# Routing of sparse experts reordered in a four-layer graph network

**Profiler page.** The page is one execution under the profiler, slowest core; times in us unless marked ns, Lnnn a source line. Parts: engine busy times, 40 slices in busy tenths (PEclk is TensorE's granted clock), DMA queues, the critical chain, the costliest instruction groups (busy, mean ns, idle before and its releaser), DMA issues.

```text
span 1206.5 us, 20994 instructions
## 1 busy us (share of the span) xinstructions
PE 1078.2 (89%) x7516; PEld 922.7 (76%) x7516; DVE 574.1 (48%) x1778; ACT 413.3 (34%) x985; POOL 221.9 (18%) x202
## 2 busy tenths in 40 slices
PE   9999898989989999877889999767768998999995
PEld 9999476675789899856789999555557778888884
DVE  8998562643654200558652001466764346322223
ACT  1001463544633333248324444165631110222220
POOL 2000030000015200435130002255531010300004
PEclk9999899999998999977879999866659998999998
DMA  6000010000019899300058997100002000877772
GB/s 190 1 1 1 1 36 1 35 0 18 1 36 324 304 329 320 113 0 2 1 195 299 319 317 244 27 1 1 1 1 70 1 1 11 282 264 249 262 272 78
DMA packets 40999, 139.04 MB, mean 115 GB/s; under 512 B 9482, under 2 KB 24074, under 8 KB 29924
## 3 DMA queue, kind: packets, MB, share of 16 engines
q1 hardware_dynamic: 31744, 124.28, 29.3%
q0 software_dynamic: 9184, 13.83, 4.0%
HBM read 125.42 MB, written 12.61 MB: 114 GB/s over the span
## 4 chain that ended last, share of the span: by engine, by line
PE 72%; DVE 14%; issue 4%; POOL 3%; ACT 3%; DMA 2%; POOLq 0%; DVEq 0%; SPq 0%; ACTq 0%
PE PS L944 16%; PE PS L965 12%; PE PS L718 8%; PE PS L682 6%; PE PS L732 6%; PE PS L659 5%; PE PS L667 5%; PE PS L708 3%; POOL VS L563 3%; PE PS L800 2%; DVE WA L1470 2%; PE PS L892 1%; PE PS L854 1%; DMA slot_results<-row_space 1%; PE PS L652 1%
## 5 line engine op out<-in xcount | busy, mean ns | idle before, releaser
L944 PE MATMUL PS<-XB,WA 128*128 128x128 f32 (+1 forms) x1904 | 236.8, 283 | 3.3 <-ACT XB L1235 1.3
L944 PEld LDWEIGHTS PS<-XB,WA 128*128 128x128 f32 (+1 forms) x1904 | 227.9, 190 | 14.8 <-issue 8.0
L965 PE MATMUL PS<-WB,HT 128*128 128x256 f32 x748 | 173.6, 382 | 1.9 <-DVE row_space L1796 1.9
L965 PEld LDWEIGHTS PS<-WB,HT 128*128 128x128 f32 x748 | 136.7, 190 | 23.7 <-issue 7.9
L718 PE MATMUL PS<-ident,WB 125*125 125x125 f32 x600 | 117.4, 337 | 41.8 <-DVE WA L1470 28.4
L718 PEld LDWEIGHTS PS<-ident,WB 125*125 125x125 f32 x600 | 94.5, 231 | 66.1 <-issue 60.5
L1250 ACT ACTIVATE HT<-PS,WA 128x128 f32<-128x128 f32 x272 | 85.0, 364 | 147.0 <-PE PS L944 147.0
L1796 DVE COPY row_space<-PS 128x256 f32<-128x256 f32 x45 | 19.1, 424 | 229.2 <-PE PS L965 229.0
L667 PE MATMUL PS<-ident 128*128 128x128 f32 x880 | 114.5, 294 | 5.0 <-POOL ident L490 2.2
L667 PEld LDWEIGHTS PS<-ident 128*128 128x128 f32 x880 | 112.0, 210 | 6.1 <-POOL ident L490 2.2
L1160 ACT ACTIVATE WB<-WB,nmx 125x625 f32<-125x625 f32 x120 | 97.5, 812 | 54.7 <-PE PS L718 30.6
(11 more groups left out here) (330 smaller groups left out, 1251.1 us busy)
## 6 DMA issues: line engine op xcount, KB each, us to landing
WB<-in_l_w SPq DMA_DIRECT2D x34, 1024.0 KB
WA<-in_l_w SPq DMA_DIRECT2D x17, 1364.0 KB, 6.0
WA<-in_l_w SPq DMA_DIRECT2D x17, 1030.0 KB, 5.1
WA<-in_l_w SPq DMA_DIRECT2D x17, 1028.0 KB, 6.2
WB<-in_l_w SPq DMA_DIRECT2D x17, 640.0 KB
slot_results<-row_space SPq DMA_DIRECT2D x45, 128.0 KB, 5.5
row_space<-slot_rows SPq DMA_DIRECT2D x42, 128.0 KB, 2.1
slot_rows<-KT SPq DMA_DIRECT2D x1, 2176.0 KB, 21.6
```

The source lines that it names most:

```text
L944: last = pe.matmul(HB[j % 2][0:w, k * SLOTS:(k + 1) * SLOTS], WA[s][:, f * n1 + at:f * n1 + at + w], XB[:, s, f, :], start=(f == 0), stop= ...
L965: last = pe.matmul(YB[:, 0:D], HT[0:w, m, 0:SLOTS], WB[s][0:w, m * D:(m + 1) * D], start=(m == 0), stop=(m == len(hid) - 1))
```

**Timings so far.**

| | before |
|---|---|
| time, median of 3 | 1208.86 us (1208.28 to 1209.62) |
| time of the profiled execution | 1208.7 us |
| its span | 1206.5 us |
| TensorE (PE) busy | 1078.2 us, 89% |
| VectorE (DVE) busy | 574.1 us, 48% |
| ScalarE (ACT) busy | 413.3 us, 34% |
| GpSimd (POOL) busy | 221.9 us, 18% |
| chain that ended last: PE, DVE, issue | 72%, 14%, 4% |
| mean granted TensorE clock | 0.919 of full speed |

**Task.**

```python
x = x + L0_gnn(_layernorm(x), edge_index, ...)
xf = _layernorm(x)
gate_logits = xf @ Wg + bg                      # 625 x 8
top_w, top_i = jax.lax.top_k(gate_logits, 2)
top_w = jax.nn.softmax(top_w, axis=-1)
w_dense = jnp.sum(jax.nn.one_hot(top_i, 8) * top_w[..., None], axis=1)
out = jnp.zeros_like(xf)
for e in range(8):
    h = jax.nn.gelu(xf @ W1[e] + b1[e], approximate=False)
    out = out + w_dense[:, e:e + 1] * (h @ W2[e] + b2[e])
x = x + out
```

**Patch.** Routing: the weights (`dense_weights`) come after the selection and, in l3, after the places. Counts of earlier tiles are formed by TensorE from SEL; SEL and its constants are F16. Block numbers come from comparisons and sums. The first block is gathered from the rows themselves (FIRST, two experts' places joined by a minimum) in place of ZH and ZL; the splits come behind. Activation tables are loaded ahead (`load_table`). In l0 the counts' logarithms and turns come ahead of the rows' turn. Turns wait for each normalised tile, and one half of the turned copy goes to VectorE, save for l1f. l1's second normalisation takes its variance from the first. The closing sums go by tile, as does the last store.

```diff
             def turn(name, warm):
                 keep_warm(PS[:, 0, 0:128], warm)
+                for t in range(T):
+                    if t < T - 1:
+                        pe.wait_ge(norm_tile, NORMED[name] + t + 1)
+                    else:
+                        pe.wait_ge(ln_out, OUTS[name] + 1)
+                    turn_tile(t)
...
-                keep_warm(PS[:, 3, 0:128], 12)
+                keep_warm(PS[:, 3, 0:128], 8)
                 pe.wait_ge(selected, q + 1)
-                pe.matmul(G0[0:R, 8:T * 8], ones[:, 0:R], UPTO[:, 0:T - 1, :].rearrange("p t e -> p (t e)"),
-                          start=False, stop=True, skip_group_check=True)
-                pe.matmul(G0[:, 64:72], ones[:, :], UPTO[:, T - 1, :], start=True, stop=True).then_inc(ranked, 1)
+                for t in range(T - 1):
+                    pe.matmul(RANK[:, (t + 1) * EXPERTS:].rearrange("p (t e) -> p t e", e=EXPERTS), ones[:, 0:R],
+                              SEL[:, t, :].unsqueeze(1).broadcast_to([R, T - 1 - t, EXPERTS]),
+                              start=False, stop=(t == T - 2), skip_group_check=True)
+                for t in range(T):
+                    last = pe.matmul(TOTAL, ones[:, :], SEL[:, t, :], start=(t == 0), stop=(t == T - 1),
+                                     skip_group_check=True)
+                last.then_inc(ranked, 1)
...
-                keep_warm(PS[:, 3, 0:128], 20)
+                keep_warm(PS[:, 3, 0:128], 4)
                 pe.wait_ge(wt_done, q + 1 if name != "l3" else 4)
-                pe.wait_ge(blocks_known, q + 1)
...
+                def first_rows():
+                    pe.wait_ge(perm_ready, 3 * q + 1)
+                    for f in range(KC):
+                        for t in range(T):
+                            last = pe.matmul(GB[:, f, SLOTS:2 * SLOTS], source[:, t, f * 128:(f + 1) * 128],
+                                             FIRST[:, t, :], start=(t == 0), stop=(t == T - 1))
+                    last.then_inc(gathered, 1)
...
                     if c == 0:
-                        pe.wait_ge(parts_ready, q + 1)
-                        gather(0, [1])
+                        first_rows()
...
                     if c == 0:
+                        pe.wait_ge(parts_ready, q + 1)
                         gather(1, [0, 1])
...
-            turn(Z, TURN["l0f"], ln_out, OUTS["l0f"] + 1, 30)
+            turn_counts()
+            turn("l0f", 4)
             route(0, TURN["l0f"])
-            turn_counts()
-            sparse_experts("l0")
+            sparse_experts("l0", Z)
...
                 # ScalarE, sparse_experts
+                load_table(ACT.Silu if name == "l3" else ACT.Gelu)
...
-            turned_in(TURN["l0f"], XT)
+            for t in range(T):
+                log_counts(LNC2, t, self_loops, t + 1)
             for t in range(T):
                 act.wait_ge(count_turned, t + 1)
                 act.activation(CT[:, :, t * R:(t + 1) * R], H5[t % 2][0:R, 0:T, 0:R], ACT.Copy).then_inc(ct_copied, 1)
+            turned_in(TURN["l0f"], XT, 1)
+            load_table(ACT.Exp)
             route(0)
-            for t in range(T):
-                log_counts(LNC2, t, self_loops, t + 1)
...
                 # VectorE, route: after the maxima and route_arg
+                for t in range(T):
+                    own.step(v.max_index(I8[:, t, :], M8[:, t, :], LG[:, t, :]))
+                own.wait()
+                own.step(v.tensor_copy(IF[:, :, :], I8[:, :, 0:2]))
+                own.wait()
+                own.step(v.tensor_tensor(OHK[:, :, :, :], iota8[:, :, :].unsqueeze(2).broadcast_to([R, T, 2, EXPERTS]),
+                                         IF[:, :, :].unsqueeze(3).broadcast_to([R, T, 2, EXPERTS]), ALU.is_equal))
+                own.wait()
+                v.tensor_tensor(SEL[:, :, :], OHK[:, :, 0, :], OHK[:, :, 1, :], ALU.add).then_inc(selected, 1)
+                dve.wait_ge(route_exp, {0: 1, 1: 2, 3: 6}[k])
...
                 # VectorE, place_blocks: all of it but the last lines
+                dve.wait_ge(ranked, q + 1)
+                own.step(v.tensor_tensor(FULL[:, :, :], TOTAL.unsqueeze(2).broadcast_to([P, EXPERTS, T]),
+                                         iota_p[:, 0:T].unsqueeze(1).broadcast_to([P, EXPERTS, T]), ALU.is_gt))
+                own.wait()
+                own.step(v.tensor_reduce(NB[:, :], FULL[:, :, :], AX.X, ALU.add))
+                own.wait()
+                own.step(v.tensor_tensor(NBE[:, :, :], NB[:, :].unsqueeze(1).broadcast_to([P, EXPERTS, EXPERTS]),
+                                         lower[:, :, :], ALU.mult))
+                own.wait()
+                own.step(v.tensor_reduce(BASE[:, :], NBE[:, :, :], AX.X, ALU.add))
+                own.wait()
+                own.step(v.tensor_tensor(EOP[:, :, :],
+                                         BASE[:, 1:EXPERTS].unsqueeze(1).broadcast_to([P, BL, EXPERTS - 1]),
+                                         iota_b[:, :].unsqueeze(2).broadcast_to([P, BL, EXPERTS - 1]), ALU.is_le))
+                own.step(v.scalar_tensor_tensor(RK[:, :, :], over_tiles(BASE[0:R, :], EXPERTS), float(SLOTS),
+                                                RANK.rearrange("p (t e) -> p t e", t=T), ALU.mult, ALU.add))
+                own.wait(1)
+                own.step(v.tensor_reduce(EOB[:, :], EOP[:, :, :], AX.X, ALU.add))
+                own.wait(1)
+                own.step(v.tensor_tensor(OHW[:, :, :, :], OHK[:, :, :, :],
+                                         RK[:, :, :].unsqueeze(2).broadcast_to([R, T, 2, EXPERTS]), ALU.mult))
+                own.wait(1)
+                v.tensor_copy(EOU[:, :], EOB[:, :]).then_inc(blocks_known, 1)
+                own.wait()
+                own.step(v.tensor_reduce(POS[:, :, :], OHW[:, :, :, :], AX.X, ALU.add))
+                own.wait()
+                own.step(v.tensor_tensor(POS0[:, :], POS[:, :, 0], POS[:, :, 1], ALU.min))
+                own.step(v.tensor_copy(POSU[:, :, :], POS[:, :, :]))
+                own.step(v.tensor_scalar(POSM[:, :, :], POS[:, :, :], float(LATE * SLOTS - 1), None, ALU.min))
+                own.wait(2)
+                v.tensor_tensor(FIRST, iota_s[0:R, :].unsqueeze(1).broadcast_to([R, T, SLOTS]),
+                                POS0[:, :].unsqueeze(2).broadcast_to([R, T, SLOTS]), ALU.is_equal).then_inc(perm_ready, 1)
...
                 # VectorE, sparse_experts, after the blocks
+                for t in range(3):
+                    rows_of(t)
                 dve.wait_ge(scattered, 2 * (q + 1))
                 for t in range(T):
-                    own.step(v.tensor_tensor(X[:, t, :], X[:, t, :], OUT[t][0:R, :], ALU.add))
-                own.wait()
+                    if t >= 3:
+                        rows_of(t)
+                    late_rows_of(t)
```

More of the change, by code:

```diff
@@ L178, in graph_network @@
         RS = sb("RS", [R, 8])
+        VE2 = sb("VE2", [R, T])
+        RS2 = sb("RS2", [R, T])
         FST = sb("FST", [P, KC, 2, 6])
@@ L192, in graph_network @@
         IF = sb("IF", [R, T, 2])
+        M2 = sb("M2", [R, T, 2])
         E2 = sb("E2", [R, T])
@@ L214, in graph_network @@
         iota_e = sb("iota_e", [P, EXPERTS])
[L215 to L218, removed]
+        before = sb("before", [R, R], F16)
+        ones = sb("ones", [R, P], F16)
+        SEL = sb("SEL", [R, T, EXPERTS], F16)
+        lower = sb("lower", [P, EXPERTS, EXPERTS])
         OHK = sb("OHK", [R, T, 2, EXPERTS])
+        OHW = sb("OHW", [R, T, 2, EXPERTS])
+        FIRST = QT[0:R, :, :].rearrange("p c n -> p (c n)")[:, 0:T * SLOTS].rearrange("p (t s) -> p t s", t=T)
         WDT = sb("WDT", [R, T, INFO], F32R)
         node_of = sb("node_of", [R, T, 1])
-        CNI = sb("CNI", [P, EXPERTS], I32)
+        FULL = sb("FULL", [P, EXPERTS, T])
         NB = sb("NB", [P, EXPERTS])
-        INC = sb("INC", [P, EXPERTS])
+        NBE = sb("NBE", [P, EXPERTS, EXPERTS])
         BASE = sb("BASE", [P, EXPERTS])
@@ L227, in graph_network @@
         POS = sb("POS", [R, T, 2])
+        POS0 = sb("POS0", [R, T])
         EOB = sb("EOB", [P, BL])
         EOU = sb("EOU", [P, BL], U32)
+        EOP = sb("EOP", [P, BL, EXPERTS - 1])
         EOH = sb("EOH", [P, BL, EXPERTS])
@@ L398, in graph_network @@
         DOWN = 1.0e-3
+        NORMED = {k: (T - 1) * i for i, k in enumerate(["l0f", "l1g", "l1f", "l2g", "l2f", "l3g", "l3f"])}
         STAGE = {"l0": 0, "l1": 1, "l3": 2}
@@ L477, in _ @@
             load_blocks("l3", a["l3_w13"], a["l3_w2"])
-            sp.wait_ge(x_ready, 1)
-            sp.dma_start(out, X[:, :, :]).then_inc(out_sent, 16)
-            sp.wait_ge(out_sent, 16)
+            for t in range(T):
+                sp.wait_ge(x_ready, t + 1)
+                sp.dma_start(out[:, t, :], X[:, t, :]).then_inc(out_sent, 16)
+            sp.wait_ge(out_sent, 16 * T)
         @block.gpsimd
@@ L517, in _ @@
             pool.memset(ones[:, :], 1.0).then_inc(route_consts, 1)
```

(160 more changed lines are left out.)

66 lines of the change are left out of this document (13 added, 53 removed).

**After the run.** Change in run time: -3.7%.

The changed kernel took 1165.07 us (median of 4 executions, 1156.46 to 1168.16); the kernel before took 1208.57 us (median of 4) beside it. The ratio is 0.963, with a 95% interval of 0.9606 to 0.9655: 43.5 us less.

What follows compares the result with a forecast made beforehand. TensorE was taken to bound the kernel, except at three sparse expert stages where VectorE's small dependent operations set the time. Routings 24 to 26, closing sums and turns made about 38 us, 3 held back: 1173 us, range 1163 to 1185.

Steps and rivals of the forecast that it cites:

- its terms for the routings: Three expert-stage routings: 9 to 10 in the first, plus 0.5 and 1, then 8 and 7; summed as 24 to 26 us.
- held back 3: Taken off the sum of about 38 us for weights landing later and a lower TensorE clock.
- 12 to 13 us from logits to first block: First routing: 2.3 us to the selection, 3.7 to block numbers, about 6 more; 22.1 before, so 9 to 10 saved.
- l1 and l3 were put at 8 and 7: Second routing like the first without the exponential's wait, 8 us saved; last, warming of 7.41 us shrinks to a fifth, 7.
- a table load off the chain: First routing: taking an activation table load off the first block gives about 1 us.
- The count logarithms moved ahead: First routing: count logarithms placed before the count copies return about 0.5 us.
- Closing sums and the end: Stage ends: sums and statistics of five tiles shrink to one tile's, 2.7 us saved twice, about 3 at the end.
- Turns: A 2.27 us turn on the chain mostly hides behind normalised tiles: about 1.7 at each of four places, 6 to 7.
- The rival, a lower clock for TensorE: Less warming keeps TensorE slow through several blocks per stage, weights still late, everything given back: about 1215 us; slower, chance 0.03.

Runs made afterwards that it cites:

- the kernel with only the order changed: Kernel before, with the first block gathered from unsplit rows once places are known, splits behind it, warming cut to 8 and 4: 1199.97 us, ratio 0.9929.

**Why the prediction was right, and where its sum was off.**

The kernel was forecast to take 1173 us, with 1163 to 1185 as the range; it took 1165.07. The direction and the mechanism were right; the gain was 43.5 us where 36 was forecast. The measured time lies 2 us inside the range, and two of the four executions (1156.46 and 1162.30 us) lie below it. The forecast's sum was also taken low: its terms for the routings (9 to 10, 0.5, 1, 8 and 7) make 25.5 to 26.5, not 24 to 26, and all its terms as written make 38.4 to 41.4, of which it took 38 and held back 3.

**The main cause.** At each of the three sparse expert stages, TensorE's first block has to wait for the later of two things, its weights and its gathered rows, and both hung on one string of small VectorE operations. The change shortened the string up to the weights' request, and took the splits out of the way of the first rows. With only the routings changed, and turns, sums and the last store as before, the kernel took 1176.05 us: 32.0 of the 43.5 us. In the traces, from the logits to the first block's first matmul the three stages took 63.9 us before and 36.7 after.

**Both halves count.** With the shorter string alone (and the tables loaded ahead and the short warming, but not the rest of the change) 15.2 us were gained, with the first block gathered early from the rows themselves alone (and the short warming) 8.6, with both 32.0. And with the whole change but the first block gathered from the split parts, the weights were asked for as early, 5.9 us after the logits in l1, yet the kernel took 1183.73 us, 18.7 more. That both needed each other beyond this is not shown: the kernel with only the order changed kept one wait, for the block numbers ahead of the matmuls that add the experts' bias, that the whole change drops. Where that wait held the first block back, in l0 and l3, both halves together gained 3.7 and 5.4 us more up to the first block's start than the sum of the two; in l1, where it did not, 1.3. Nor were the pieces of the string (softmax behind the selection, counts on TensorE, shorter block numbers) timed one by one; in l0's trace what TensorE needs for the ranks is there 5.45 us sooner after the logits (2.28 against 7.73), and 2.95 us of the 7.73 had been a wait for an exponential.

**The term for the routings was too small.** The forecast took 12 to 13 us from logits to first block, and 24 to 26 us for all. The first number held: 12.2, 11.7 and 12.7 us. But l1 and l3 were put at 8 and 7 and gave 9.4 and 7.9, and in l0 the first block ran 2.2 us shorter besides (12.11 to 9.92), where 1 was forecast for a table load off the chain. That load of 1.28 us stood between the first block's matmuls before, as the chain shows; after, it runs beside the bias matmuls.

```profile
365.39 2.06 PE PS L944 x8
...
367.52 1.28 ACT L1250
...
369.49 2.05 PE PS L944 x16
```

With only the order changed, l0's first block still had the load in it but ran at full clock, and took 11.18 us: 1.26 of the 2.2 us is the load, and 0.93 the clock (0.85 before), for which the forecast had no gain. Up to the second block's result the three routings gave 29.7 us. The count logarithms moved ahead were to return 0.5; a wait of 2.95 us for the exponential is gone, but the stretch up to l0's logits is 0.62 us longer. The Trainium skill, page "ScalarE: Activation LUTs", section "What ACT_TABLE_LOAD costs", gives about 1283 ns for a load, which this trace bears out, and about 1380 ns of drain with it, which it does not: in l0 before, the activation begins 0.01 us after the load's end, so the switch cost 1.28 us on the chain here.

**What made the string short.** Dependent operations of 125 x 5 up to 125 x 80 elements took 0.16 to 0.24 us each in l0 after, so the number of them counts, hardly their size: one comparison of 125 x 80 took 0.24 us where two of 125 x 40 had taken 0.20 each. The Trainium skill, page "VectorE: DVE Perf Modes", section "Rules for kernel authors", says the same for chained operations: keep their count low. The trace agrees.

**Closing sums and the end: right.** Forecast were 2.7 us at each of two stages and about 3 at the end. From GpSimd's first read to the last statistic it is 22.8 us before and 20.1 after in l0, 22.5 and 20.1 in l1; from the second block's copy in l3 to the end, 152.9 and 149.9. Between the second copy and that first read 1.1 us were lost in l0 and 0.9 in l1; this stretch of l0 took from 103.9 to 108.0 us in the eight traces, so it is not shown that the change costs them.

**Turns: somewhat too much was forecast.** They were to save about 1.7 us at each of four places, 6 to 7 in all. At the end of l0 it is 1.18 us (4.80 to 3.62), at the end of l1 1.67 (4.89 to 3.22), and the stretches with l0's two layer turns got 1.2 and 1.35 shorter: 5.4 in all. The last tile's transposes and a copy of 0.82 us on VectorE still come after the last tile is normalised.

**The rival, a lower clock for TensorE: not what happened.** The forecast named as its strongest rival that less warming would leave TensorE slow for several blocks and give everything back, at 1215 us. The first blocks of l0, l1 and l3, each to its copied result, ran at granted clocks of 1.00, 0.84 and 0.85 after (1.00 is 2.4 GHz throughout) and 0.85, 0.80 and 0.87 before, and all second blocks at 1.00 in both. With the warming put back to 12 and 20 matmuls all three ran at 1.00, but TensorE came to them 7.5 us later in all, and the kernel took 1171.74 us, 6.7 more. With the routings alone and the short warming they ran at 1.00 as well, l1's in 9.78 us against 11.51 with the whole change, so the clock there does not follow from the cut warming alone. The lower clock cost the traced execution of the whole change about 1.7 us in each of l1 and l3; larger savings in the routings covered that, and the 3 us held back for clock and weights were not needed.

**What now ends last.** In l1 and l3 the landing of the first weights (4.82 and 6.39 us from the request) stands in the chain. In l0 it is TensorE: its bias matmuls end 1.0 us after the first rows were picked, and the gather behind them, at a clock of 0.61, takes 3.93 us. With the splits alone put back ahead of the block numbers, the first blocks started 1.7 to 3.6 us later and the kernel took 1170.08 us, 5.0 more, so the string up to the request still counts.

**What to carry to other kernels.**

Where a stage starts with what two strings deliver, work out when each one arrives: shortening one of them gains only as far as the other arrives, and what still stands between them and the stage (here the wait ahead of the bias matmuls) can hide the rest. On a string of tiny dependent operations count operations, and move to behind the hand-over whatever the next engine does not need at once. Matmuls that only keep TensorE warm belong where it waits anyway; once the wait is shorter than they are, they are the wait.

**What the runs showed of the hardware.**

The granted clock differs between traces of kernels whose code in that stretch is the same: the first block of l1 ran at 0.84 (full speed for only part of 11.51 us) in the trace of the whole change, and at 1.00 (2.4 GHz throughout, 9.78 us) in the trace of a kernel with the same routings and the turns and sums of before. The four executions of the whole change differ in it too and order themselves by it: mean granted clocks of 0.926, 0.928, 0.933 and 0.942 go with spans of 1166.3, 1166.1, 1160.6 and 1154.7 us, while the times spread by 1.0% (1156.46 to 1168.16), where those of the kernel before spread by 0.24% (1206.77 to 1209.62).

Splitting rows into two rounded parts saved TensorE nothing in a gather of 128 columns: with the whole change but the first block gathered from the parts, it took 20 matmul records and 4.51 us in l1, at a granted clock of 0.50 (1.2 GHz); from the unsplit rows, where 10 matmuls have two records each, 4.49 us in l3, at 0.53 (the kernel before with only the order of the first block changed). At full clock it took 2.39 us from the parts (l3 of the kernel before) and 2.44 from the unsplit rows (l1 of the whole change with the warming put back).
